# The second cross attention of a two-layer decoder: keys on the partitions for a second set of scores, maxima as extra contraction rows, sums from a column of ones

## The chip, the cores and the metric

One Trainium2 chip, all 8 cores. Each core computes 128 of the 1024 rows of the output; cores 0 to 3 take the first batch entry, cores 4 to 7 the second. Nothing is exchanged between cores. The metric is the device time of the slowest core in microseconds (us). Engine names are those of the profile: PE is TensorE's matrix multiplication, PEld its weight load, DVE is VectorE, ACT ScalarE, POOL GpSimd, SP SyncE, which only issues transfers here.

## The reference

```python
# x: (2, 512, 512), ctx: (2, 1024, 512), 16 heads of 32
x = x + self_attention0(layernorm(x))
x = x + linear_cross_attention(layernorm(x), ctx)
x = x + mixture_of_experts0(layernorm(x))
x = x + self_attention1(layernorm(x))
x = x + cross_attention1(layernorm(x), ctx)     # the part that is changed
x = x + mixture_of_experts1(layernorm(x))

def cross_attention1(x, context, ...):          # IMG_LEN = 257
    q     = rms_norm(linear(x, q_w, q_b), norm_q_w)              # heads of 32
    k     = rms_norm(linear(context[:, 257:], k_w, k_b), norm_k_w)
    v     = linear(context[:, 257:], v_w, v_b)                   # 767 text keys
    k_img = rms_norm(linear(context[:, :257], k_img_w, k_img_b), norm_k_img_w)
    v_img = linear(context[:, :257], v_img_w, v_img_b)           # 257 image keys
    out = attention(q, k_img, v_img) + attention(q, k, v)        # two softmaxes, added
    return linear(out, o_w, o_b)
```

Per core and head the part has 128 queries and 1024 keys, 257 of an image and 767 of a text, each group with a softmax of its own.

## The kernel before, in words

The program of each engine is written out by hand, in one order, stage after stage: A0, X0, F0 (layer 0), A1, X1, F1 (layer 1). Every engine runs its list in order, waiting on semaphores; nothing is moved by a planner. Matrix products in fp32r take each operand as a high and a low part; where the contraction is 32 long, three products (high by high, high by low, low by high) lie one above another in 96 contraction rows.

**Layout of X1.** A "stack" holds four heads' keys: 96 rows by four heads by 1024 keys. There are four stacks and two places for them (`K2S`: the tiles QS and KS), so stack m = 2 takes the place of stack 0 and m = 3 that of stack 1. Each stack comes by three transfers of 512 KB from an HBM tensor (`x1_sp_keys`, L2476), issued by SP once the last matmul that reads the place has ended. Queries (`Q2S`) lie in the tile XT for all heads.

**The loop over 16 heads in X1.** For head h PE makes the scores with queries on the partitions, two matmuls of 512 keys (`x1_pe_scores`, L2297). DVE takes the minimum of each key group (the queries carry a factor -1/sqrt(32), so it is the maximum's counterpart; L2400). ACT makes the exponentials with that minimum as its bias and their sums on the way (L2453). DVE takes reciprocals (L2407) and multiplies the probabilities, in place in SBUF (L2410). PE turns them, eight transposes of 128 by 128 (L460, as `turn`), ACT copies the turned ones out of PSUM (L2426), and once per two heads PE multiplies them by the values, 18 matmuls (L2321: nine key tiles, two heads; the key tile that holds both image and text is used twice, each time with the other group's values set to zero). All heads add up in one PSUM bank, with features on the partitions, ready as input of the output product (L443).

Scores of head h+2 are made ahead, before the turns of head h. `keep_warm` (L256) puts matmuls on zeros into places where PE would otherwise pause.

**Beside the loop** POOL splits the weights of the next stage into high and low parts: a CAST (L418) and then a subtraction (L432), for one weight chunk of 128 by 2048 after another, in the order X1o, F1h0, F1h1, F1h2, F1d0. SP's list is: stacks 0 and 1, chunks F1h0, F1d0, F1d1, stack 2, F1h1, stack 3, F1h2, F1h3, and, after the last values, F1h4 and the rest.

## Time and profile before

| | us |
|---|---|
| runs of the kernel before (3) | 752.95, 759.86, 760.67 |
| median | 759.86 |
| span of the profiled execution, slowest core (core 1) | 755.2 |
| spans of the eight cores | 745.2 to 755.2 |
| X1's loop on that core, from the first reduction of scores to the output product | 638.13 to 699.52 |

The page of the profile gives the profiled execution by its span, from the first to the last instruction of the slowest core; the runs' own times lie between 2.3 below it and 5.5 above it. Engine lines say how long an engine was busy and with how many instructions. A line of the timeline says when a group of like instructions began, how long it lasted, and in brackets how long the engine had been idle before it and what ended that; "issue" is idle time with no wait that the profile shows. `PEclk` in a table of windows is TensorE's granted clock as a share of 2.4 GHz. A matmul in fp32 shows as two records, so 18 matmuls read as x36.

### The profile page before, as it was taken

What the parts mean: (1) busy time and instruction counts of PE and PEld (TensorE: products, weight loads), DVE (VectorE), ACT (ScalarE), POOL (GpSimd) and SP (SyncE); (2) the same over time, 40 slices, a digit from 0 to 9 for tenths busy, and PEclk for the clock granted to TensorE, in tenths of its full rate; (3) what the DMA queues carried; (4) which work ended last, traced back from release to release, by engine and by line L of the source; (5) the groups of instructions that cost most, each with busy time, mean ns of one, the idle gap of its engine ahead of it and who ended that gap; (6) DMA issues with size and microseconds to landing.
All of it is one profiled execution on the core that took longest, in us unless ns stands there. A gap on an engine that the chain in (4) does not pass through costs nothing.

```text
span 755.2 us, 9217 instructions; the slowest of 8 cores (745.2 to 755.2 us)
## 1 busy us (share of the span) xinstructions
PE 621.8 (82%) x3151; PEld 461.5 (61%) x3151; DVE 526.2 (70%) x822; ACT 341.3 (45%) x533; POOL 199.0 (26%) x145
## 2 busy tenths in 40 slices
PE   7977989999998986869998998503846994869998
PEld 3854545678876764658866776402724471657676
DVE  6884357546368684679988999558538559895494
ACT  5022457602233251478767777311214603856482
POOL 5742113303142143000123331061045007170000
PEclk8988789999999998989999999955977997999999
DMA  7478587232041366999999999560294343750742
GB/s 200 128 239 207 141 237 238 61 84 85 1 139 36 107 158 190 264 316 341 327 324 332 331 336 311 177 203 0 87 259 156 80 88 112 176 160 1 279 139 70
DMA packets 53366, 134.45 MB, mean 178 GB/s; under 512 B 7032, under 2 KB 27032, under 8 KB 43720
## 3 DMA queue, kind: packets, MB, share of 16 engines
q1 hardware_dynamic: 46856, 103.71, 46.9%
q0 software_dynamic: 4304, 26.22, 10.5%
q10 hardware_dynamic: 2160, 3.93, 1.4%
q8 instruction: 26, 0.43, 0.2%
q14 instruction: 20, 0.16, 0.1%
HBM read 112.93 MB, written 19.66 MB: 176 GB/s over the span
## 4 chain that ended last, share of the span: by engine, by line
PE 41%; DMA 19%; DVE 15%; issue 12%; ACT 4%; POOL 4%; SPq 4%; POOLq 0%; DVEq 0%; ACTq 0%
PE PSUM L443 26%; DMA RAW<-weights_in 6%; DMA Q<-weights_in,more_i 3%; PE PSUM L460 3%; DMA RAW<-weights_in,more_i 2%; PE PSUM L766 2%; DMA QS<-MR 2%; DVE WR L432 2%; POOL f_rows_in L1394 2%; DMA ROW<-weights_in,more_i 2%; PE PSUM L732 2%; DVE XT L470 1%; PE PSUM L754 1%; DMA f_rows_out<-PB 1%; DVE WR L418 1%
## 5 line engine op out<-in xcount | busy, mean ns | idle before, releaser
L443 PE MATMUL PSUM<-WR,XT 128*128 128x512 f32 (+1 forms) x744 | 179.6, 394 | 10.4 <-DVE XT L470 9.4
L443 PEld LDWEIGHTS PSUM<-WR,XT 128*128 128x128 f32 x744 | 137.3, 193 | 41.7 <-issue 13.7
L432 POOL TENSOR_TENSOR WR<-RAW,WR 128x2048 fp32r<-128x2048 f32 (+1 forms) x21 | 71.5, 3413 | 68.7 <-DVE WR L418 68.3
L443 PE MATMUL PSUM<-WR,SRC 128*128 128x512 f32 x336 | 85.2, 408 | 4.5 <-DVE XT L470 3.6
L460 PE MATMUL PSUM<-ident,PB 128*128 128x128 f32 x300 | 47.9, 296 | 47.3 <-DVE PB L517 29.2
L443 PEld LDWEIGHTS PSUM<-WR,SRC 128*128 128x128 f32 x336 | 64.2, 196 | 19.2 <-issue 6.1
L460 PEld LDWEIGHTS PSUM<-ident,PB 128*128 128x128 f32 x300 | 37.3, 150 | 58.3 <-DVE PB L517 30.6
L465 ACT ACTIVATE XT<-PSUM 128x512 fp32r<-128x512 f32 x49 | 27.7, 597 | 62.4 <-PE PSUM L460 61.5
L815 DVE TENSOR_REDUCE nmx<-PSUM 128x1 f32<-128x384 f32 (+3 forms) x48 | 28.1, 598 | 34.3 <-PE PSUM L733 33.9
L443 PE MATMUL PSUM<-XT,WR 128*128 128x512 f32 x168 | 41.6, 409 | 4.7 <-issue 4.7
L432 DVE TENSOR_TENSOR WR<-RAW,WR 128x2048 fp32r<-128x2048 f32 (+1 forms) x22 | 44.3, 2030 | 0.0
L443 PE MATMUL PSUM<-KS,XT 128*128 128x512 f32 x168 | 41.2, 394 | 2.5 <-DVE XT L470 2.5
L425 ACT ACTIVATE WR<-RAW 128x2048 fp32r<-128x2048 f32 x18 | 34.4, 1911 | 17.5 <-DMA RAW<-weights_in 11.6
L526 POOL TENSOR_TENSOR rs<-rs,small 128x1 f32<-128x1 f32 x19 | 12.9, 681 | 110.1 <-DVE rs L505 95.4
L443 PEld LDWEIGHTS PSUM<-XT,WR 128*128 128x128 f32 x168 | 33.1, 199 | 12.3 <-issue 5.3
L443 PEld LDWEIGHTS PSUM<-KS,XT 128*128 128x128 f32 x168 | 30.9, 188 | 10.2 <-issue 4.0
L470 DVE TENSOR_TENSOR XT<-PSUM,XT 128x512 fp32r<-128x512 f32 x49 | 32.2, 682 | 5.3 <-ACT XT L465 5.0
L906 ACT ACTIVATE PB<-PSUM 128x512 f32<-128x512 f32 (+2 forms) x48 | 24.5, 522 | 24.6 <-PE PSUM L755 24.3
L732 PE MATMUL PSUM<-KS,QS 128*128 128x128 f32 (+3 forms) x64 | 26.3, 462 | 6.2 <-DMA KS<-k_hl 5.4
L256 PE MATMUL PSUM<-idle_rows 128*128 128x512 bf16 x99 | 30.2, 458 | 1.2 <-DVE idle_rows L2618 1.2
L754 PE MATMUL PSUM<-QS,KS 128*128 128x512 f32 (+3 forms) x64 | 25.1, 431 | 5.5 <-DMA QS<-MR 5.5
L397 POOL DMA_INDIRECT Q<-weights_in,more_i x5 | 7.3, 1469 | 82.5 <-DVE WR L432 77.8
(297 smaller groups left out, 1265.1 us busy)
## 6 DMA issues: line engine op xcount, KB each, us to landing
RAW<-weights_in SPq DMA_DIRECT2D x36, 1024.0 KB, 8.3
Q<-weights_in SPq DMA_DIRECT2D x6, 1024.0 KB
CT<-ctxT_in SPq DMA_DIRECT2D x17, 256.0 KB, 4.7
AO<-weights_in SPq DMA_DIRECT2D x4, 1024.0 KB, 9.0
ROW<-weights_in SPq DMA_DIRECT2D x4, 1024.0 KB, 10.2
f_rows_in<-idle_rows SPq DMA_DIRECT2D x2, 1920.0 KB, 11.2
QS<-f_rows_in SPq DMA_DIRECT2D x15, 256.0 KB, 10.6
f_rows_out<-PB ACTq DMA_DIRECT2D x15, 256.0 KB, 8.1
```

Source lines behind the costliest of these rows:

```text
L256: pe.matmul(PS[b], idle_rows[:, 0:P], idle_rows[:], start=True, stop=True)
L425: act.activation(slot_view(chunk)[:, 0, 0:blocks_of(chunk)], raw_place(chunk)[1], ACT.Copy).then_inc(*split_mark(hi_sem(chunk), chunk, None))
L432: eng.tensor_tensor(dst, raw_place(chunk)[1][:, :, cols], hi, ALU.subtract).then_inc(*split_mark(lo_sem(chunk), chunk, part))
L443: ins = pe.matmul(dst, lhs(l, kb), rhs(r, kb), start=first and kb == 0 and n == 0, stop=last and kb == blocks - 1 and n == 2)
L460: ins = pe.transpose(ps[:, g * P:(g + 1) * P], src[:, g * P:(g + 1) * P], ident[:])
L465: act.activation(dst, grid(bank(key)), ACT.Copy).then_inc(*mark("hi", key))
L470: v.tensor_tensor(dst, grid(bank(key)), hi.bitcast(F32), ALU.subtract).then_inc(*frees(key))
L732: pe.matmul(ps[:, first:first + n], QS[:, slot(x, jj), i * P:n], KS[:, slot(x, jj), 0:n], start=True, stop=False)
L754: pe.matmul(ps[:, cols], KS[:, slot(x, jj), k], QS[:, slot(x, jj), q], start=True, stop=False)
L766: ins = pe.matmul(bank(key)[64 * jj:64 * jj + 64, kt * P:S], V0[:, kt, 2 * x + jj, :], pb_slot(x, n)[:, score_cols(n, jj)], start=kt == 0, ...
L815: v.tensor_reduce(dst, src, AX.X, ALU.max).then_inc(*frees(key))
L906: act.activation(score_rows(n, pb_slot(x, n)), score_rows(n, bank(key)), ACT.Exp, scale=A0_SCALE).then_inc(*frees(key))
```

## The change

Only X1 is changed, with the size of a few helper tiles.

- **Scores are made twice.** First as before, with queries on the partitions (`x1_pe_max`, two matmuls of 512 keys, 96 rows), only for the minima. Then with keys on the partitions (`x1_pe_scores`): eight matmuls per head, 104 contraction rows, 128 keys by 128 queries each.
- **The minima go in as contraction rows 96 to 103.** DVE writes their negatives as a high and a low part (`x1_dve_minus`), for two heads at a time; PE turns them in one matmul (`x1_pe_rows`), ACT copies the eight rows above the queries (`x1_act_rows`). On the side of the keys the eight rows hold ones and zeros that pick head and key group (`x1_act_parts`, written once by eight ACT instructions at the start of X1 from a small tile `key_sel`). The exponential then has no bias, no sum, and writes the probabilities already turned.
- **The values get a 33rd column of ones** per head (`V2`), so that row 32 of each product is the sum of the exponentials. Image and text are accumulated apart, one PSUM bank for four heads. ACT copies it out (`x1_act_sums`), PE turns it back (`x1_pe_back`), DVE takes reciprocals, multiplies and adds the two groups (`x1_dve_out`), and at the end the result is turned and split as the input of the output product.
- **Gone** are the reciprocal and the multiplication of probabilities, the turns of them and the copies of the turned ones.
- The loop now runs over eight pairs of heads. The transfers of the key stacks are the same; SP issues stack m when the second scores of head 4m-5 are done, the last to read the place.

```diff
+        MAX_RING, KQ_RING, ROW_RING, SUM_RING, BACK_RING = (0, 1), (2, 3, 4), (5,), (6,), (7,)
+        PARTS = [(1, slice(IMG, SC)), (0, slice(0, IMG))]
+        PAIRS = NH // 2
+        STEPS1 = [(kt, kt, 0) for kt in range(SPLIT + 1)] + [(kt, kt + 1, 1) for kt in range(SPLIT, NC)]
...
+        def x1_pe_max(pe, h):
             m, i = divmod(h, 4)
...
             for j in range(2):
                 key = ("X1", "s", h, j)
...
+                pe.matmul(open_bank(pe, key, MAX_RING), Q2S[0:96, i, m * P:(m + 1) * P],
+                          K2S[m % 2][0:96, i, j * 512:(j + 1) * 512], start=True, stop=True).then_inc(*fills(key))
+        def x1_pe_rows(pe, p):
+            key = ("X1", "mt", p)
+            pe.wait_ge(*when("x1_ms", p))
+            pe.matmul(open_bank(pe, key, ROW_RING)[96:P, 0:P], MSX[:, p % 2, :].bitcast(F32), ident[:],
+                      start=True, stop=True).then_inc(*fills(key))
+        def x1_pe_scores(pe, h):
+            m, i = divmod(h, 4)
+            if h % 2 == 0:
+                pe.wait_ge(*freed(("X1", "mt", h // 2)))
+            if h in (0, 4):
+                pe.wait_ge(*when("key_part", h // 4))
+            for c in range(2):
+                key = ("X1", "t", h, c)
+                ps = open_bank(pe, key, KQ_RING)
+                for n in range(4):
+                    kt = 4 * c + n
+                    ins = pe.matmul(ps[:, n * P:(n + 1) * P], K2S[m % 2][:, i, kt * P:(kt + 1) * P],
+                                    Q2S[:, i, m * P:(m + 1) * P], start=True, stop=True)
+                ins.then_inc(*fills(key))
+        def x1_pe_values(pe, p, steps):
+            m, half = divmod(p, 2)
+            key = ("X1", "acc", m)
+            if 0 in steps:
+                if half == 0:
+                    open_bank(pe, key, SUM_RING)
+                if p == 0:
+                    pe.wait_ge(*when("x1_ones", 0))
+                for h in (2 * p, 2 * p + 1):
+                    for c in range(2):
+                        pe.wait_ge(*freed(("X1", "t", h, c)))
+            for n in steps:
+                kt, tile, part = STEPS1[n]
+                cols = slice(256 * half + P * part, 256 * half + P * part + P)
                 for j in range(2):
...
+                    ins = pe.matmul(bank(key)[64 * j:64 * j + 33, cols], V2[:, tile, 2 * p + j, :],
+                                    x1_probs(2 * p + j)[:, kt * P:(kt + 1) * P],
+                                    start=n in (0, SPLIT + 1), stop=n in (SPLIT, len(STEPS1) - 1))
+            if len(STEPS1) - 1 in steps:
+                ins.then_inc(*mark("x1_pv", p))
+        def x1_pe_back(pe, m):
...
+            for n in range(4):
+                ins = pe.transpose(ps[:, n * P:n * P + 97], SUMS[0:97, n * P:(n + 1) * P], ident[0:97, 0:97])
+            ins.then_inc(*fills(key))
...
-            keep_warm(pe, PAIR_RING, 9)
-            x1_pe_scores(pe, 0)
-            x1_pe_scores(pe, 1)
-            keep_warm(pe, PT_RING2, 9)
-            for i in range(NH + 2):
-                if i == NH + 1:
-                    keep_warm(pe, S_RING, 5)
-                if i + 2 < NH:
-                    x1_pe_scores(pe, i + 2)
-                if i >= 3 and i % 2:
-                    x1_pe_values(pe, i - 3)
-                elif i < 2:
-                    keep_warm(pe, PT_RING2, 3)
-                if i < NH:
-                    x1_pe_turns(pe, i)
-            keep_warm(pe, S_RING, 7)
-            pe.wait_ge(*freed(("X1", "acc")))
+            keep_warm(pe, MAX_RING, 9)
+            x1_pe_max(pe, 0)
+            x1_pe_max(pe, 1)
+            keep_warm(pe, KQ_RING, 5)
+            x1_pe_rows(pe, 0)
+            x1_pe_max(pe, 2)
+            keep_warm(pe, KQ_RING, 2)
+            early, late = range(0, 5), range(5, len(STEPS1))
+            for p in range(PAIRS + 1):
+                if p < PAIRS:
+                    x1_pe_scores(pe, 2 * p)
+                    if 2 * p + 3 < NH:
+                        x1_pe_max(pe, 2 * p + 3)
+                if p:
+                    x1_pe_values(pe, p - 1, early)
+                if p < PAIRS:
+                    x1_pe_scores(pe, 2 * p + 1)
+                    if 2 * p + 4 < NH:
+                        x1_pe_max(pe, 2 * p + 4)
+                    if p + 1 < PAIRS:
+                        x1_pe_rows(pe, p + 1)
+                if p:
+                    x1_pe_values(pe, p - 1, late)
+                if p >= 3 and p % 2:
+                    x1_pe_back(pe, p // 2 - 1)
+            x1_pe_back(pe, KB - 1)
+            keep_warm(pe, MAX_RING, 5)
+            pe.wait_ge(*when("x1_out", KB - 1))
+            turn(pe, ("X1", "oT"), OUT1, KQ_RING)
+            keep_warm(pe, MAX_RING, 6)
+            pe.wait_ge(*freed(("X1", "oT")))
...
+        def x1_dve_low(v, h):
+            for j in range(2):
+                v.wait_ge(*filled(("X1", "s", h, j)))
+            for part, cols in PARTS:
+                v.tensor_reduce(lowx[:, h, part:part + 1], x1_scores(h)[:, cols], AX.X, ALU.min).then_inc(
+                    *frees(("X1", "s", h, part)))
+        def x1_dve_minus(v, p):
...
+            least = lowx[:, 2 * p:2 * p + 2, :].rearrange("p h c -> p (h c)")
+            parts = MSX[:, p % 2, 0:8].rearrange("p (c l) -> p l c", l=2)
+            v.tensor_scalar(parts[:, 0, :], least, -1.0, None, ALU.mult).then_inc(*mark("v_step", ("x1_ms_hi", p)))
+            v.wait_ge(*when("v_step", ("x1_ms_hi", p)))
+            v.scalar_tensor_tensor(out=parts[:, 1, :], in0=least, scalar=-1.0, in1=parts[:, 0, :].bitcast(F32),
+                                   op0=ALU.mult, op1=ALU.subtract).then_inc(*mark("x1_ms", p))
+        def x1_dve_out(v, m):
+            key = ("X1", "back", m)
+            v.wait_ge(*filled(key))
+            r = zden[:, m % 2, 0:8].rearrange("p (a c j) -> p a c j", a=2, c=2)
+            turned = bank(key).rearrange("p (a c j f) -> p a c j f", a=2, c=2, j=2)
+            v.reciprocal(r, turned[:, :, :, :, 32]).then_inc(*mark("v_step", ("x1_rcp", m)))
+            v.wait_ge(*when("v_step", ("x1_rcp", m)))
+            for c in range(2):
+                ins = v.tensor_tensor(PART1[:, c, :].rearrange("p (a j f) -> p a j f", a=2, j=2), turned[:, :, c, :, 0:32],
+                                      r[:, :, c, :].unsqueeze(3).broadcast_to([P, 2, 2, 32]), ALU.mult)
+            ins.then_inc(*frees(key))
+            v.wait_ge(*freed(key))
+            v.tensor_tensor(OUT1[:, m * P:(m + 1) * P], PART1[:, 0, :], PART1[:, 1, :], ALU.add).then_inc(*mark("x1_out", m))
         def x1_dve(v):
             ln_stats(v, "X1", OWN)
+            v.tensor_copy(MSX, idle_rows[:, 0:64].rearrange("p (s n) -> p s n", s=2))
+            for tile in range(NC + 1):
+                name = {SPLIT: "img", SPLIT + 1: "txt"}.get(tile)
+                one = V2[:, tile, :, 32:33]
+                ins = v.tensor_copy(one, cs(name).unsqueeze(1).broadcast_to([P, NH, 1])) if name else v.memset(one, 1.0)
+            ins.then_inc(*mark("x1_ones", 0))
...
+            x1_dve_low(v, 0)
+            x1_query_lo(v, 2)
+            x1_dve_low(v, 1)
+            x1_dve_minus(v, 0)
+            x1_query_lo(v, 3)
+            x1_dve_low(v, 2)
+            for p in range(PAIRS):
+                if p + 1 < PAIRS:
+                    x1_dve_low(v, 2 * p + 3)
+                    x1_dve_minus(v, p + 1)
+                if p >= 4 and p % 2 == 0:
+                    x1_dve_out(v, p // 2 - 2)
+                if 2 * p + 4 < NH:
+                    x1_dve_low(v, 2 * p + 4)
+            x1_dve_out(v, KB - 2)
+            x1_dve_out(v, KB - 1)
+            turned_lo(v, ("X1", "oT"), XT[:, 1, :, 0:P], XT[:, 0, :, 0:P])
...
+        def x1_act_rows(act, p):
+            m, i = divmod(2 * p, 4)
+            key = ("X1", "mt", p)
+            act.wait_ge(*filled(key))
+            act.activation(XT[96:104, 0, i:i + 2, m * P:(m + 1) * P],
+                           bank(key)[96:104, 0:P].unsqueeze(1).broadcast_to([8, 2, P]), ACT.Copy).then_inc(*frees(key))
+        def x1_act_exp(act, h, c):
+            key = ("X1", "t", h, c)
+            act.wait_ge(*filled(key))
+            if h >= 4 and c == 0:
+                act.wait_ge(*when("x1_pv", h // 2 - 2))
+            act.activation(x1_probs(h)[:, c * 512:(c + 1) * 512], bank(key), ACT.Exp, scale=-1.0).then_inc(*frees(key))
...
+        def x1_act_parts(act):
...
+            for n, t in enumerate((QS, KS)):
+                dst = t[96:104, :, :].rearrange("p (i j c) n -> p i j (c n)", i=2, j=2)
+                for q in range(4):
+                    j, (lo, hi) = q // 2, ((0, IMG), (IMG, SC))[q % 2]
+                    ins = act.activation(dst[:, :, j, lo:hi],
+                                         key_sel[96:104, q:q + 1].unsqueeze(1).broadcast_to([8, 2, hi - lo]), ACT.Copy)
+                ins.then_inc(*mark("key_part", n))
         def x1_act(act):
+            x1_act_parts(act)
...
-                sp.wait_ge(*filled(("X1", "s", 4 * m - 5, 1)))
+                sp.wait_ge(*filled(("X1", "t", 4 * m - 5, 1)))
```

How the rows move. PE, from the matmul after which SP issues stack 2 to the first one that reads it. Before (heads 4 to 8; head 3, the one that SP waits for, stands three rows higher):

```order
L2297 MATMUL PSUM<-KS,XT 128x512 x2
L460 MATMUL PSUM<-ident,PB 128x128 x8
L2297 MATMUL PSUM<-KS,XT 128x512 x2
L2321 MATMUL PSUM<-PB,VB 32x128 x18
L460 MATMUL PSUM<-ident,PB 128x128 x8
L2297 MATMUL PSUM<-KS,XT 128x512 x2
L460 MATMUL PSUM<-ident,PB 128x128 x8
L2297 MATMUL PSUM<-KS,XT 128x512 x2
L2321 MATMUL PSUM<-X,VB 32x128 x18
L460 MATMUL PSUM<-ident,PB 128x128 x8
L2297 MATMUL PSUM<-QS,XT 128x512 x2
```

After (the first row is the second scores of head 3, for which SP waits; the last row is the maxima of head 8):

```order
L2328 MATMUL PSUM<-XT,QS 128x128 x8
L2306 MATMUL PSUM<-KS,XT 128x512 x2
L2313 MATMUL PSUM<-ident,MS 32x128
L2348 MATMUL PSUM<-PB,VB 33x128 x8
L2328 MATMUL PSUM<-XT,KS 128x128 x8
L2306 MATMUL PSUM<-KS,XT 128x512 x2
L2348 MATMUL PSUM<-PB,VB 33x128 x10
L2328 MATMUL PSUM<-XT,KS 128x128 x8
L2306 MATMUL PSUM<-QS,XT 128x512 x2
```

Between the two lay the scores of heads 4 to 7, four heads' turns and two sets of values; now there lie the maxima of heads 6 and 7, one matmul that turns minima, the second scores of heads 4 and 5 and, in two pieces, one set of values.

DVE, at the start of X1, from the statistics of the layer norm to its result. Before:

```order
L492 BN_STATS st<-X 128x6
L494 BN_AGGR mv<-st 128x2
L505 TENSOR_SCALAR rs<-mv 128x1
L432 TENSOR_TENSOR WR<-RAW,WR 128x4x128 x2
L512 TENSOR_SCALAR PB<-X,mv,rs 128x512
```

After:

```order
L496 BN_STATS st<-X 128x6
L498 BN_AGGR mv<-st 128x2
L509 TENSOR_SCALAR rs<-mv 128x1
L2460 CAST MS<-idle_rows 128x64
L2464 MEMSET VB 128x16 x2
L2464 COPY VB<-small 128x16 x2
L2464 MEMSET VB 128x16 x5
L436 TENSOR_TENSOR WR<-RAW,WR 128x4x128 x2
L516 TENSOR_SCALAR PB<-X,mv,rs 128x512
```

Ten small instructions have come between the statistics and the two subtractions. L505 and L509 are what POOL waits for, L512 and L516 are what PE waits for.

DVE in the loop, for two heads. Before:

```order
L2400 TENSOR_REDUCE low<-PSUM 128x1 x2
L2407 RECIPROCAL einv<-esum 128x2
L2410 TENSOR_SCALAR PB<-PB,einv 128x257
L2410 TENSOR_SCALAR PB<-PB,einv 128x767
L2400 TENSOR_REDUCE low<-PSUM 128x1 x2
L2407 RECIPROCAL einv<-esum 128x2
L2410 TENSOR_SCALAR PB<-PB,einv 128x257
L2410 TENSOR_SCALAR PB<-PB,einv 128x767
```

After:

```order
L2426 TENSOR_REDUCE nmx<-PSUM 128x1 x4
L2438 TENSOR_SCALAR MS<-nmx 128x4
L2440 SCALAR_TENSOR_TENSOR MS<-nmx,MS 128x4
L2426 TENSOR_REDUCE nmx<-PSUM 128x1 x4
L2438 TENSOR_SCALAR MS<-nmx 128x4
```

The large TENSOR_SCALARs on PB are gone; a small one, from the tile nmx to the tile MS, is new.

## Rows read from the trace of the kernel before

**Rows 1.** A window of core 1: X1's loop; the first line names the columns

```profile
core 1: us, PE busy (x) PEld busy (x) DVE busy (x) ACT busy (x) POOL busy (x), PEclk, DMA share, GB/s
643.20:698.00 54.80, 44.80 (x454) 35.42 (x453) 43.11 (x73) 35.46 (x88) 16.49 (x6) 0.94 0.45 116
```

**Rows 2.** Timeline, PE in one pair of heads: start, length, engine, line, work, idle before

```profile
655.57 1.89 PEld L2321 LDWEIGHTS PSUM<-X,VB 128*32 128x32 f32 x36 [0.36 <-issue]
657.66 0.85 PEld L460 LDWEIGHTS PSUM<-ident,PB 128*128 128x128 f32 x8 [0.20 <-issue]
658.51 0.71 PE L2297 MATMUL PSUM<-QS,XT 96*128 96x512 f32 x2
659.06 1.04 PE L460 MATMUL PSUM<-ident,PB 128*128 128x128 f32 x8
661.49 1.89 PEld L2321 LDWEIGHTS PSUM<-PB,VB 128*32 128x32 f32 x36 [0.36 <-issue]
```

**Rows 3.** DVE's multiplications (a group, then the timeline) and POOL's weight splits

```profile
L2410 DVE TENSOR_SCALAR PB<-PB,einv 128x257 f32<-128x257 f32 (+1 forms) x32 | 24.9, 821 | 0.6
671.52 5.94 DVE L2410 TENSOR_SCALAR PB<-PB,einv 128x257 f32<-128x257 f32 x2
672.54 4.51 POOL L432 TENSOR_TENSOR QS<-RAW,QS 128x2048 fp32r<-128x2048 f32 x1
657.41 0.88 DVE L2410 TENSOR_SCALAR PB<-PB,einv 128x257 f32<-128x257 f32 x2
```

**Rows 4.** Stage A0: a small TENSOR_SCALAR of DVE at 120.1, and POOL

```profile
L821 DVE TENSOR_SCALAR MS<-nmx x1: 1096/1096/1096, 120.1 to 120.1; 128x8 fp32r<-128x8 f32 x1
116.61 4.55 POOL L432 TENSOR_TENSOR WR<-RAW,WR 128x2048 fp32r<-128x2048 f32 x1
```

**Rows 5.** Small instructions of DVE (groups), and ACT's pause at X1's start (timeline)

```profile
L1051 DVE MEMSET VB<- 128x16 f32 x1 | 0.1, 72 | 0.0
L1216 DVE CAST router_w<-router_raw 128x32 fp32r<-128x32 f32 x2 | 0.3, 168 | 0.0
616.61 0.60 ACT L465 ACTIVATE XT<-PSUM 128x512 fp32r<-128x512 f32 x1 [12.34 <-PE PSUM L460]
```

**Rows 6.** Timeline at the start of the loop

```profile
633.28 1.19 PE L2297 MATMUL PSUM<-QS,XT 96*128 96x512 f32 x2 [6.12 <-DVE XT L2362]
638.13 1.29 DVE L2400 TENSOR_REDUCE low<-PSUM 128x1 f32<-128x257 f32 x2
```

**Rows 7.** Timeline, weight loads of fp32r with eight moving columns (stage F1)

```profile
708.46 1.41 PEld L443 LDWEIGHTS PSUM<-router_w,XT 128*128 128x128 f32 x12 [1.13 <-DVE XT L470]
```

**Rows 8.** Stacks 2 and 3: timeline and times to landing (last: an earlier stack)

```profile
644.35 0.72 PE L2297 MATMUL PSUM<-QS,XT 96*128 96x512 f32 x2
645.11 1.27 SPq L2476 DMA_DIRECT2D QS<-k_hl  x3
QS<-k_hl SPq DMA_DIRECT2D x1, 512.0 KB, 10.1
655.67 1.33 SPq L2476 DMA_DIRECT2D KS<-k_hl  x3
KS<-k_hl SPq DMA_DIRECT2D x1, 512.0 KB, 10.8
672.63 0.71 PE L2297 MATMUL PSUM<-KS,XT 96*128 96x512 f32 x2
QS<-k_hl SPq DMA_DIRECT2D x1, 512.0 KB, 9.0
```

**Rows 9.** Windows after a pause of PE of 4.2 us that ends at 677.5

```profile
676.00:678.00 2.00, 0.48 (x2) 0.48 (x3) 2.00 (x3) 0.00 (x0) 2.00 (x2) 0.50 0.00 0
682.00:684.00 2.00, 2.00 (x26) 1.72 (x23) 1.64 (x4) 0.00 (x0) 0.00 (x0) 0.82 0.00 0
```

**Rows 10.** Timeline from the last values to the output product

```profile
698.07 0.60 ACT L2456 ACTIVATE XT<-PSUM 128x512 fp32r<-128x512 f32 x1 [2.53 <-PE PSUM L2321]
699.52 3.02 PE L443 MATMUL PSUM<-WR,XT 128*128 128x512 f32 x12
```

147 lines of the change are left out of this document (57 added, 90 removed).

## The prediction

> **What bounds the kernel now.** X1's loop takes 54.8 us of a span of 755.2. The table of windows says first that nothing in it is full: PE is busy 44.8, DVE 43.1, ACT 35.5, with the clock granted at 0.94 [rows 1]. So I went to the timeline of two heads. From one set of values to the next is 661.49 - 655.57 = 5.92 us [rows 2]. PE's own work in them, from the starts of neighbouring groups: two pairs of score matmuls at 0.55 (658.51 to 659.06), two times eight transposes at 1.04, and values 1.89, together 5.1; the rest is the chain of scores, DVE, ACT, PE, ACT that each head goes through. What a reader should see next is DVE: its multiplications on PB are busy 24.9 us, although a head's two take 0.88, and 16 x 0.88 = 14.1. The missing 10.8 us lie where POOL's subtraction runs beside them: the two that begin at 671.52 last 5.94 and end when POOL's TENSOR_TENSOR ends (672.54 + 4.51 = 677.05) [rows 3]. PE then has no work, and the clock is down to 0.50 at 676 and back at about 682.7 (0.82 over the window 682 to 684) [rows 9]. Finally the transfers: stack 2 is issued at 645.11 as soon as head 3's scores end (644.35 + 0.72), its third part is issued last (about 645.9) and takes 10.1 more, so the stack is there at 656.0. It is first read at 658.51, 13.4 after head 3's scores. Stack 3 is issued at 655.67, there at about 656.6 + 10.8 = 667.4, read at 672.63 [rows 2, 8]. Today they are hidden by 2.5 and 5.2 us.
>
> **Edits that cost nothing or little.** ACT's eight instructions for the constant rows cover 514 or 1534 elements in a partition; at 0.60 per 512 they take at most 4 x 0.6 + 4 x 1.8 = 9.6 us, inside ACT's pause of 12.34 before X1's first copy [rows 5]. Without that pause they would delay the layer norm. The stride of 33 in the values adds nothing that I count. Ten small instructions of DVE come between the layer norm's statistics and its result, behind which POOL had been done: seven MEMSETs at 0.072 and three copies at 0.168 [rows 5] make **+1.0** (0.5 to 1.6), since all of X1's start is one chain. POOL's splits start with that chain, so the four query copies wait for POOL as they did, and the first reduction begins 1.0 later than 638.13 [rows 6].
>
> **PE's price for two heads.** Second scores: 16 matmuls with a fresh weight tile and only 128 moving columns; the nearest row is 12 loads in 1.41, 0.118 each [rows 7]; I take 0.122, 1.0 per head. Maxima 0.55 per head, values 1.9 as before. In rows 2 PE's weight loads stand idle 0.36 before a set of values and 0.20 after it, without a wait; part of the first is the stream of the scores before. I charge 0.35 for each going to narrow outputs and back. There are two or three such goings now instead of one (early values; rows of minima and late values), so a pair costs 2.0 + 1.1 + 1.9 + 0.9 = **5.9**, and 0.45 more where sums are turned back. DVE needs about 2 x 1.29 for reductions [rows 6] and 0.4 for the minima's rows, ACT four exponentials at 0.6 and a small copy, 2.9: both fit inside.
> The Trainium skill's page "TensorEngine Tiling (Array Packing)", section "Tiling Modes", says that changing the tiling mode drains TensorE. By that rule every change of width costs and a pair is 5.9; without it a pair would be 5.0, and the sum below about 4 us less over the pairs that count.
>
> **The step that decides: stacks 2 and 3.** SP now issues stack 2 after head 3's *second* scores, and maxima run a pair ahead. Between the two PE has (the order rows of PE) maxima of heads 6 and 7, one matmul of minima, 18 values, second scores of heads 4 and 5: 1.1 + 0.3 + 1.9 + 2.0 + 0.6 for widths = **5.9 us**. The stack needs 656.0 - 645.07 = **10.9** [rows 8] and the transfers and the F1h1 load issued behind them are the same. So PE reaches head 8's maxima 5.0 too early and stands, with rows, late values and second scores of the next pair queued behind them; DVE and ACT run dry after it. The same repeats for stack 3 between heads 7 and 12. Behind stack 2 in SP's queue stand F1h1, stack 3, F1h2 and F1h3; the last split by POOL, F1d0's, would then end near 702, before F1 begins, so nothing else is late. Two pauses of 5 us are longer than the 4.2 us after which rows 9 show half clock for 5.2 us; I charge 2.3 for each (half speed over 4.6).
> The bounds of a stack's time: 9.8 (the first stack, third part issued 0.8 after the first, 9.0 to landing) and 11.7 (stack 3, 667.4 - 655.67) [rows 8].
>
> **The sum**, from the first reduction to the output product, today 699.52 - 638.13 = 61.4 [rows 6, 10]:
> - until the first second scores 6.1: reduction 1.3, maxima at half clock 1.3 (1.19 in rows 6), five warming matmuls 2.1, minima's rows 0.3, maxima and two warmers 1.1;
> - pair 0, without values, bound by DVE's reductions, 4.8; then 4.1 to the end of head 3's second scores;
> - stack 2: 10.9;
> - 6.1 of work and 2.3 of clock until head 7's second scores end: 8.4;
> - stack 3: 10.9;
> - the rest of pair 4 2.0, pair 5 6.35, pair 6 5.4, pair 7 4.9, last values 2.1, clock 2.3: 23.0; and 1.2 for POOL. The small TENSOR_SCALAR that makes the minima's rows does wait for POOL: one of its kind took 1.096 at 120.1 and ended as POOL's TENSOR_TENSOR did (116.61 + 4.55) [rows 4]. F1h2's split starts after head 11's second scores and meets the minima of pair 7; earlier meetings lie under the stacks' waits. Bounds 0 and 4.5. The large multiplications, and their 10.8 us, are gone, but PE would stand for the stacks in that time anyhow;
> - the end: today 1.45, from ACT's copy at 698.07 to 699.52 [rows 10]; now ACT's copy 0.6, four turns 0.7, DVE's four small steps 1.4 (no row shows them; between 4 x 0.17 [rows 5] and 4 x 0.65, half of the 1.29 in rows 6), four turns 0.8, ACT 0.7, DVE 0.8 and a hand-over 0.3: 5.3.
>
> Total 74.7, that is 13.3 more, and 1.0 in front: **+14.3**. F1 is not shortened: its first loads start with the last values as before. 755.2 + 14.3 = 769.5 for the span. The median of the runs is 4.7 above the span of the profile; with it the forecast is **774**.
>
> **Rivals.**
> 1. *The stacks land in time, no wait* (0.15). For it: three parts of 512 KB in 10.9 us are only 144 GB/s, so something else than the amount may set the time. Against it: in all three cases shown the third part took 9.0 us or more from its issue [rows 8]. It decides from 5.9 us on. Then: 6.1 + 4.8 + 5 x 5.9 + 0.9 + 5.4 + 4.9 + 2.1 + 5.3 + 3 for POOL = 62.0, +1.0 in front: +1.6, 761, not slower by what can be told.
> The page "SBUF — State Buffer" of the Trainium skill, section "Summary: rules for kernel authors", gives about 358 GB/s for transfers from HBM; by that estimate the 1.57 MB take 4.4 us and this rival wins. The trace speaks against it with 10.9.
> 2. *The stacks land in time and PE's pair is near 5.1*, since the weight loads and widths hide better than charged; 7 x 0.8 less than rival 1 and no meeting with POOL: 752. For it: 10.8 us of waits for POOL do leave the path. I give 0.07.
> 3. *Values of 33 columns no longer run two at a time.* Today's values go to two column groups and each costs 0.105; if 33 columns took the array one after the other, 80 values behind stack 3, 18 between the stacks and 10 before would each add 0.11: +12 on the forecast, 786. Against it: the 64-column values of stage A0 are not slower. 0.08.
> 4. *The waits are there, but cost less*: pauses end sooner (9.8) and the clock holds: 2.2 + 4.6 less, 767. This belongs to the forecast's own range.
>
> **Chances and range.** The bounds with no row to settle them (two stack times -2.2 to +1.6, clock -4.6 to +1, POOL -1.2 to +3.3, the end -0.7 to +1.2, front -0.5 to +0.6) rarely all fall on one side; I take -10 to +10. Forecast, with rival 4 in it: 0.70, own range 764 to 784. Rival 1 0.15, rival 2 0.07, rival 3 0.08. About 1% either way (7.6 us, so 752.3 to 767.5) is what can be told from no change. Slower: 0.70 less a tenth of it that falls under 767.5, plus rival 3: 0.71. Same: 0.15 + 0.07 = 0.22. Faster: rival 2, 0.07. The range 758 to 785 takes in rival 1's value and most of the forecast's, and leaves out rivals 2 and 3.
>
> **What the profile of the changed kernel would show.** PE waiting for a DMA ahead of L2306 twice, 4 to 6 us each, with the stack's transfers landing 10 to 12 after the second scores of heads 3 and 7, and a granted clock of 0.5 after both. Pairs of 5.9 from the other stretches. L2438 near 0.17, but some at 1 to 4.5 beside L436 on POOL. 5.3 from the last values to the output product. The first reduction at 639.1. If instead PE waits nowhere for key_stack, the decisive step is wrong; if pairs are 7.8, rival 3 holds.

## The result: slower by 2.4%

The changed kernel takes **778.06 us** in the median of 4 runs (772.14 to 779.79), the kernel before 760.26 (4 runs, 752.95 to 765.64): a ratio of 1.0244, 95% interval 1.0195 to 1.0294. The forecast was 774, in the case that it called the likeliest. The profiled run took 778.95, its longest span is core 1's. Ratios here and below leave out slow executions, in which as a rule the cores of one die ran at a lower clock, and which every kernel has; this left four of ten runs with pauses filled, and two of four each with more idle matmuls alone and with dense turns.

Two cores in the list of spans and clocks (before: 755.2 and 745.6):

```profile
core 1: 777.2 us, clock 0.881
core 2: 752.8 us, clock 0.914
```

Core 1's loop, first reduction to output product, in the table of windows: start and end, length, busy time of PE, PEld, DVE, ACT and POOL, granted clock, DMA share, GB/s. First as a whole of the kernel before (61.4 us, to set beside [rows 1]), then of the kernel after, then after in stretches:

```profile
638.10:699.50 61.40, 51.30 (x473) 38.18 (x473) 48.30 (x83) 39.78 (x98) 16.49 (x6) 0.91 0.40 104
...
636.10:721.40 85.30, 74.99 (x500) 53.82 (x500) 32.69 (x68) 25.51 (x46) 16.20 (x6) 0.67 0.32 89
...
636.10:643.00 6.90, 5.42 (x14) 2.10 (x14) 4.01 (x10) 0.38 (x1) 0.00 (x0) 0.50 0.00 0
643.00:656.00 13.00, 12.53 (x59) 9.81 (x57) 5.58 (x12) 3.96 (x7) 0.00 (x0) 0.50 0.01 2
656.00:668.50 12.50, 11.38 (x63) 8.38 (x62) 2.91 (x6) 3.36 (x6) 0.00 (x0) 0.50 0.74 170
668.50:680.00 11.50, 11.48 (x72) 8.09 (x74) 4.04 (x7) 3.74 (x7) 6.41 (x2) 0.58 0.11 44
680.00:689.40 9.40, 4.76 (x55) 3.86 (x49) 3.16 (x10) 2.28 (x4) 0.00 (x0) 0.94 0.99 222
689.40:698.00 8.60, 8.60 (x50) 5.85 (x50) 2.91 (x6) 2.77 (x5) 0.00 (x0) 0.50 0.45 186
698.00:717.00 19.00, 17.24 (x182) 13.97 (x180) 8.40 (x14) 7.10 (x13) 9.79 (x4) 0.90 0.00 1
```

The reader should see two things. DVE has lost 15.6 us of work and ACT 14.3, and it helps nothing: PE is busy 75 of 85 us. And from 643 to about 678 PE hardly pauses (12.53 of 13.00, 11.38 of 12.50, 11.48 of 11.50) although its clock is at 0.50, its lower level, which it had before the loop. In 680 to 689.4 it is the other way round: full clock, and PE idle for half of the stretch.

The timeline of PE and SP on core 1 around the two stacks (start, length, engine, line, work, idle before):

```profile
654.99 1.97 PE L2328 MATMUL PSUM<-XT,QS 104*128 104x128 f32 x8
656.99 1.27 SPq L2588 DMA_DIRECT2D QS<-k_hl  x3
...
663.12 2.35 PE L2348 MATMUL PSUM<-PB,VB 128*33 128x128 f32 x20
665.40 1.97 PE L2328 MATMUL PSUM<-XT,KS 104*128 104x128 f32 x8
668.52 1.22 PE L2306 MATMUL PSUM<-QS,XT 96*128 96x512 f32 x2 [1.15 <-DMA QS<-k_hl]
...
674.95 2.35 PE L2348 MATMUL PSUM<-PB,VB 128*33 128x128 f32 x20
677.23 1.50 PE L2328 MATMUL PSUM<-XT,KS 104*128 104x128 f32 x8
...
680.85 1.09 PE L2328 MATMUL PSUM<-XT,QS 104*128 104x128 f32 x8
681.77 0.68 PE L2306 MATMUL PSUM<-QS,XT 96*128 96x512 f32 x2
682.38 1.29 PE L2348 MATMUL PSUM<-PB,VB 128*33 128x128 f32 x20
683.60 1.11 PE L2328 MATMUL PSUM<-XT,QS 104*128 104x128 f32 x8
689.35 1.22 PE L2306 MATMUL PSUM<-KS,XT 96*128 96x512 f32 x2 [4.64 <-DMA KS<-k_hl]
```

Both waits are there. Head 8's maxima follow the issue of stack 2 by 668.52 - 656.99 = 11.5 us; yet PE waited only 1.15, because at half clock its work in between had grown from 5.9 to 10.4. A head's second scores take 1.97 at half clock and 1.09 at full, twenty matmuls of values 2.35 and 1.29. On the other cores the waits (stack 2, stack 3) were 4.0 and 4.1, 4.8 and 5.1, 3.8 and 3.5, 4.0 and 3.4, 2.9 and 1.9, 3.8 and 2.3; core 0 had one, of 3.6. Their loops take 71.5 to 82.9 us at clocks of 0.76 to 0.88; before, all eight took 60.2 to 62.8 at 0.88 to 0.93.

### The profile page after: what moved, and what is told of

Read it like the earlier page. It is cut to its first block, busy times and chain, and to the rows that moved or that the text cites. A ratio compares the mean times of both kernels' runs of the same rounds, so it can differ in the third digit from the quotient of the medians.

```text
span 777.2 us, 9204 instructions; the slowest of 8 cores (752.8 to 777.2 us)
## 1 busy us (share of the span) xinstructions
PE 644.5 (83%) x3178; PEld 476.7 (61%) x3178; DVE 512.9 (66%) x817; ACT 335.6 (43%) x489; POOL 195.6 (25%) x145
## 4 chain that ended last, share of the span: by engine, by line
PE 48%; DMA 17%; DVE 15%; issue 11%; POOL 3%; ACT 3%; SPq 2%; POOLq 0%; DVEq 0%; ACTq 0%
PE PSUM L447 27%; DMA RAW<-weights_in 3%; PE PSUM L464 3%; DMA KS<-k_hl 3%; PE PSUM L770 2%; DMA RAW<-weights_in,more_i 2%; PE PSUM L736 2%; PE PSUM L2328 2%; DVE WR L436 2%; POOL f_rows_in L1398 2%; DMA Q<-weights_in,more_i 1%; DMA AO<-weights_in,more_i 1%; DMA QS<-k_hl 1%; PE PSUM L2348 1%; PE PSUM L758 1%
## 5 line engine op out<-in xcount | busy, mean ns | idle before, releaser
L464 PE MATMUL PSUM<-ident,PB 128*128 128x128 f32 x172 | 30.2, 306 | 38.5 <-DVE PB L521 27.4
L469 ACT ACTIVATE XT<-PSUM 128x512 fp32r<-128x512 f32 x50 | 28.4, 596 | 59.3 <-PE PSUM L464 58.2
L464 PEld LDWEIGHTS PSUM<-ident,PB 128*128 128x128 f32 x172 | 22.9, 157 | 45.8 <-DVE PB L521 28.8
L2426 DVE TENSOR_REDUCE nmx<-PSUM 128x1 f32<-128x767 f32 (+1 forms) x32 | 20.6, 686 | 41.5 <-PE PSUM L2306 41.5
L736 PE MATMUL PSUM<-KS,QS 128*128 128x128 f32 (+3 forms) x64 | 25.5, 449 | 11.1 <-DMA KS<-k_hl 10.4
L2519 ACT ACTIVATE PB<-PSUM 128x512 f32<-128x512 f32 x32 | 18.8, 597 | 30.6 <-PE PSUM L2328 30.3
L736 PEld LDWEIGHTS PSUM<-KS,QS 128*128 128x128 f32 x64 | 14.6, 230 | 24.4 <-issue 12.8
## 6 DMA issues: line engine op xcount, KB each, us to landing
f_rows_in<-idle_rows SPq DMA_DIRECT2D x2, 1920.0 KB, 11.6
```

The costliest lines, as they stand in the source:

```text
L464: ins = pe.transpose(ps[:, g * P:(g + 1) * P], src[:, g * P:(g + 1) * P], ident[:])
L469: act.activation(dst, grid(bank(key)), ACT.Copy).then_inc(*mark("hi", key))
L736: pe.matmul(ps[:, first:first + n], QS[:, slot(x, jj), i * P:n], KS[:, slot(x, jj), 0:n], start=True, stop=False)
L2426: v.tensor_reduce(lowx[:, h, part:part + 1], x1_scores(h)[:, cols], AX.X, ALU.min).then_inc(*frees(("X1", "s", h, part)))
L2519: act.activation(x1_probs(h)[:, c * 512:(c + 1) * 512], bank(key), ACT.Exp, scale=-1.0).then_inc(*frees(key))
```

## The experiments

**Theory W**: the two stack waits are the loss. **Theory C**: the clock is the loss; PE now sets the pace, so each stretch at half clock costs its whole length again. **Theory P**: a pair costs PE more than 5.9 us at full clock. Later C splits: **S**, pauses ahead of the loop make the clock fall, and **M**, the loop's own mix of short matmuls does. Loops are given from the first reduction to the output product, over the eight cores of the profiled run.

### No loads of stacks 2 and 3

```diff
-            if i == 0:
+            if i == 0 and m < 2:
                 pe.wait_ge(*when(f"key_stack{m % 2}", (m, 2)))
...
-                x1_sp_keys(sp, m)
```

> The changed kernel without the loads of stacks 2 and 3 (12 heads' keys are never brought in: heads 8 to 15 are scored against stacks 0 and 1 again); all other work stands. In the changed kernel the six cores with two waits of PE for these stacks waited 3.4 to 5.1 us at each, 4.8 to 9.9 us together. Theory W (the two waits are the loss): 7 to 9 us come back, ratio to before 1.012 to 1.015, and if the waits also hold the clock down, 12 or more come back, ratio at or under 1.01. Theory C (the clock is the loss: half speed from the pause ahead of the loop until deep into it, whatever the loads do): only the waits' own time comes back on cores that are at full clock, and on a core as slow as core 1 some 5 us of its 20; ratio 1.015 to 1.02, granted clock of the loop still 0.67 to 0.85. Theory P (a pair of heads costs PE more than 5.9 us at full clock): ratio 1.015 or more with the clock of the loop at 0.9.

Measured: ratio 1.0168 (1.0042 to 1.0295). No wait for a DMA is left. Six loops take 63.4 to 67.8 us at clocks of 0.80 to 0.88, two 75.9 and 77.3 at 0.72 and 0.69. The best and the worst core in the table of windows:

```profile
629.50:692.90 63.40, 57.21 (x500) 42.01 (x500) 34.99 (x67) 25.03 (x46) 14.09 (x5) 0.88 0.14 50
...
637.20:714.50 77.30, 71.02 (x501) 51.49 (x501) 35.02 (x67) 25.42 (x46) 14.12 (x5) 0.69 0.13 44
```

Same instructions, no wait for memory, 14 us apart: theory C, and since the slowest core sets the time, one core is enough. P falls: the best loop is 2 to 3 us above before's.

But this run is not the changed kernel less its two waits. In SP's list the load of F1h1 stands behind stack 2; without that stack it is issued early, so POOL's third split starts before the loop, and DVE's casts of the queries stretch to the ends of its two operations. Core 3:

```profile
616.23 13.20 DVE L2413 CAST XT<-SRC 32x512 fp32r<-32x512 f32 x4
629.24 4.56 POOL L436 TENSOR_TENSOR WR<-RAW,WR 128x2048 fp32r<-128x2048 f32 x1
630.78 3.29 DVE L2413 CAST XT<-SRC 32x512 fp32r<-32x512 f32 x1
630.90 1.19 PE L2306 MATMUL PSUM<-QS,XT 96*128 96x512 f32 x2 [6.69 <-DVE nmx L2426]
636.02 0.41 PE L2313 MATMUL PSUM<-ident,MS 128*32 128x128 f32 x2 [1.77 <-DVE MS L2440]
```

In the changed kernel the four casts take 11.6, the fifth 0.42, PE's pause is 5.09 and the last wait is absent. All eight cores show the same, some 4.5 us of new delay at the start, so the ratio understates what the two waits are worth.

### More idle matmuls ahead of the loop; and both edits

```diff
-            keep_warm(pe, MAX_RING, 9)
+            keep_warm(pe, MAX_RING, 35)
             x1_pe_max(pe, 0)
+            keep_warm(pe, KQ_RING, 20)
             x1_pe_max(pe, 1)
```

> The changed kernel with 26 more idle matmuls ahead of the first maxima's scores and 20 between those of head 0 and head 1, so that PE has no pause of 6.24 and 5.09 us there; the loads of the stacks stand. Theory C: the loop starts at full clock, its granted clock rises from 0.67-0.88 to 0.9 and above, the waits for stacks 2 and 3 grow to about 5 us each (10.9 from issue to landing against 5.9 of PE's work), and 3 to 8 us come back: ratio 1.012 to 1.018. Theory W: nothing comes back beyond 1 us, since what PE saves it waits for at the two stacks: ratio 1.022 to 1.027. If the warmers themselves are in the way (a read of the first scores delayed), the first reduction starts later than 25 us after the last product of the stage before.

> Both edits: no loads of stacks 2 and 3 (left out as in the run before) and no pause of PE ahead of the loop. What is left is the loop by itself: first reduction to second scores 6.1, eight turns of 5.9 less what the first lacks, tail 4.5 to 5.3. Theory C and W together: loop of 62 to 66 us, ratio 1.00 to 1.005. Theory C alone (waits were paid by the slow clock anyway): this equals the run with warmers alone within 0.3%. Theory P: loop of 70 or more at a granted clock of 0.9, ratio 1.012 or more.

Measured: with the idle matmuls (the warmers) alone 776.98 in the median, as the changed kernel (no ratio was formed); waits of up to 5.4 us, loops of 70.0 to 84.6. With both edits 1.018 (1.0086 to 1.0274): four loops of 63.5 to 66.5 at 0.85 to 0.89, four of 75.8 to 77.3 at 0.71 to 0.73. The warmers filled the first pause, but further on 1.3 and 0.9 us were left with the warmers alone, and with both edits, where POOL's third split comes early again, 2.9 and 1.8 to 3.3. On every core of both the clock fell within some 13 us of the first reduction. So the warmers did not do what they were for, and C's expectation of a held clock missed.

### Control: the same warmers in the kernel before

> Control: the kernel before with the same 26 and 20 more idle matmuls at its own two pauses (6.12 and 3.73 us). Its pairs are set by DVE, PE and ACT together at 5.9 us, and its clock is back at 642, so theory C expects the same to 0.3% faster (up to 2 us: the stretch of 633 to 642 at full instead of half clock, 3.40 us of 9 warmers and 1.19 of the scores). A gain over 0.5% would say that the pause costs the kernel before as well, and that the clock is no part of the difference between the two.

Measured: 0.9976 (0.9928 to 1.0024). The pause at the start costs the kernel before nothing that can be told.

### A third place for a stack

Stack 2 goes to the first weight slot, free once X1q's last product is done, and stack 3 to stack 0's place; F1's weights move one slot on.

```diff
-        F1_SLOTS = [2, 0, SLOTS, SLOTS + 1]
+        F1_SLOTS = [2, SLOTS + 1, 0, SLOTS]
...
-        K2S = [... for t in (QS, KS)]
+        K2S = [... for t in (QS, KS, WR[:, 0].rearrange("p h k n -> p (h k) n"))]
...
+            elif m == 2:
+                sp.wait_ge(*filled(last_use["X1q"]))
+                sp.wait_ge(*when("key_stack0", (0, 2)))
             else:
-                sp.wait_ge(*filled(("X1", "t", 4 * m - 5, 1)))
+                sp.wait_ge(*filled(("X1", "t", 3, 1)))
```

> The changed kernel with all its work, and a third place for a stack of keys: stack 2 is loaded into the first weight slot as soon as the last product that reads it is done (about 622), stack 3 into the place of stack 0 after head 3's second scores (about 657, needed at about 680). No wait of PE for a stack is left. Theory W + C (waits of 4.8 to 9.9 us a core, and on top a clock that falls at the start of the loop for 12 to 40 us and differs from core to core): as in the kernel without the loads, loops of 63 to 68 us on cores at a clock of 0.8 and more, 75 to 78 on a core or two that stay at half clock long, ratio 1.010 to 1.018. Theory W alone: all cores at 63 to 66, ratio 1.00 to 1.008. If the early load or the four more key rows delay the query casts or ACT, the first reduction comes later than before by 1 us or more.

Measured: **1.0075** (1.0028 to 1.0121), 764.09 us in the median of 10. No wait for a DMA; loops of 61.3 to 67.1 at 0.82 to 0.92, and one of 73.3 at 0.74. With all its work this kernel is 1.7% faster than the changed one, so the two waits were two thirds of the loss. It also came out faster than the run without the loads, which waits for them as little: here the casts take 11.6 again and the pause is 5.09, so the start lacks that run's 4.5 us of delay. That run's interval holds 1.0075 too.

### Third place with three pauses filled, and with dense work in each turn

The first has 44, 30 and 18 idle matmuls at the start in place of 9, none and 5; the second leaves the start alone and adds

```diff
+                if p < PAIRS:
+                    keep_warm(pe, BACK_RING, 4)
```

> The same with idle matmuls in all three pauses of PE ahead of the first second scores: 44, 30 and 18 in place of 9, none and 5 (with 35, 20 and 5 pauses of 2.86 and 3.11 us were left, and the clock fell on every core there). Theory S (the clock falls because of the pauses at the start): no fall at 636 to 656, every core's loop at a clock of 0.95 and above and 62 to 65 us long, ratio 1.00 to 1.006. Theory M (the clock falls because of the loop's own mix of 128 column matmuls, busy or not): it falls all the same once the first turns begin, granted clock of the loops 0.7 to 0.9, ratio 1.012 to 1.02.

> The third place, and in each of the eight turns four idle matmuls of 512 columns (0.21 us each at full clock, 0.43 at half). Theory M: the denser mix lets the clock recover sooner; the price is 4 x 0.21 x 8 = 6.8 us at full clock, and cores that would stay at half clock for 25 to 40 us recover, so loops of 70 to 73 on every core, and the longest is shorter than the 76 to 78 of the third place alone. Theory S (only the pauses count): clocks as in the third place alone, 0.7 to 0.9, and loops longer by 7 to 10: 71 to 75 on good cores, 85 on bad ones, ratio 1.025 and above.

Measured: pauses filled 1.0059 (0.9985 to 1.0132). Six loops of 63.5 to 64.8 at 0.95 to 0.97, two of 74.1 at 0.82. The clock still fell on every core, but for 4 to 17 us instead of 12 to 36, and these loops are not shorter than the 61.3 to 62.6 of the third place at 0.88 to 0.92: the warmers held up the first turns (the first second scores come 8.9 us after the first reduction on core 1, and 6.8 on core 3 of the third place). Dense turns: seven loops of 64.6 to 66.9 at 0.92 to 0.96, one of 72.7 at 0.83, whose clock stayed at 0.50 over its first 20 us in spite of them; no ratio was formed, the two runs that count took 758.12 and 761.97. Theory S alone falls with the first, and the second gave seven cores the higher clock for what it costs: M gains. One reservation: the dense turns also shorten PE's last wait for the minima from 1.72 to 0.76 us, a wait that matters below.

### Third place, second scores as long matmuls

```diff
-                for n in range(4):
+                for n in range(2):
                     kt = 4 * c + n
-                    ins = pe.matmul(ps[:, n * P:(n + 1) * P], K2S[m % 3][:, i, kt * P:(kt + 1) * P],
-                                    Q2S[:, i, m * P:(m + 1) * P], start=True, stop=True)
+                    ins = pe.matmul(ps[:, :], K2S[m % 3][:, i, kt * P:(kt + 1) * P],
+                                    Q2S[:, i, m * P:(m + 1) * P].unsqueeze(1).broadcast_to([104, 4, P]), start=True, stop=True)
```

> The third place, and a head's second scores made as four matmuls of 512 columns in place of eight of 128 (key tiles 0, 1, 4 and 5 alone, each written over its bank four times wide; tiles 2, 3, 6 and 7 are left out). A head's second scores streamed 1024 columns with eight weight loads in 1.0 us at full clock; these stream 2048 columns with four loads in 0.9 to 1.0, so PE's time of a pair stays at 5.5 to 5.9. Theory M: the clock of the loop is 0.9 and above on all eight cores, loops of 61 to 65 us, ratio 1.00 to 1.006. Theory S: it falls at the start as with the short ones and stays low 12 to 40 us, clocks 0.7 to 0.9, ratio 1.01 to 1.02.

Measured: **0.9975** (0.9929 to 1.0021), and all eight loops at 59.7 to 61.8 with clocks of 0.92 to 0.96. Core 0's timeline, then its loop, and for comparison the worst loop of the third place with short ones:

```profile
658.03 1.20 PE L2325 MATMUL PSUM<-XT,WR 104*128 104x512 f32 x4
...
626.30:686.10 59.80, 54.14 (x436) 35.70 (x436) 33.43 (x67) 24.86 (x46) 16.32 (x6) 0.96 0.31 96
...
631.70:705.00 73.30, 67.52 (x500) 48.66 (x501) 33.33 (x67) 25.25 (x46) 16.23 (x6) 0.74 0.24 73
```

A head's four long matmuls take 1.20 at full clock, its eight short ones 1.11. PE has as much to do and the same pause of 5.09 at the start, and no core stays at half clock for long. That is theory M, as far as one replacement can show it: the edit makes the matmuls longer and halves the weight loads, and which of the two counts it doesn't say.

### The fourth corner: two places, long matmuls

> The fourth corner of the square: the changed kernel as it is (two places, stacks 2 and 3 loaded after head 3's and head 7's second scores), but with a head's second scores as four matmuls of 512 columns in place of eight of 128 (half of the key tiles left out). It has the waits without the low clock. If the two losses add up, as the third place with long matmuls (0.9975) and with short ones (1.0075) say: the clock of the loop 0.9 and above, waits of 4 to 5.5 us at both stacks on every core, loops of 69 to 72 us, ratio 1.009 to 1.014. If the waits are what makes the clock fall, it is 0.7 to 0.85 here too, loops of 75 and more on several cores, ratio 1.018 and above. If the low clock had only covered the waits, 1.020 and above as well, but at a clock of 0.9.

Measured: 1.0163 (1.0098 to 1.0227); clocks 0.86 to 0.91, waits of 2.6 to 6.3 at both stacks on all cores, loops of 70.5 to 76.1. So the waits alone don't bring the clock down to 0.67 or 0.77. The square of ratios:

| second scores | two places, with waits | third place, without |
|---|---|---|
| eight of 128 columns | 1.0244 | 1.0075 |
| four of 512 columns | 1.0163 | 0.9975 |

The waits are worth 1.7% and 1.9%, the mix 0.8% and 1.0%. Each ratio is good to some 0.5% and a difference of two to some 0.7%: the waits' part is clear of that, the mix's is about as large as it, and that the two simply add is likely, not shown. What speaks for the mix more strongly is the clock of the loops.

### POOL's splits held until the queries are cast

The first reduction starts late in both kernels: DVE's four casts of the queries last 11.6 us beside POOL's splits. Third place, and the kernel before as a control, each with

```diff
+            pool.wait_ge(*when("query_lo", 3))
             for chunk in ("X1o", "F1h0", "F1h1", "F1h2", "F1d0"):
```

> The third place, and POOL's splits of X1o and F1h0 held until DVE's query casts are done. In both kernels four of these casts of 0.42 us take 11.6 us, since each one ends with a POOL operation of 2.1 or 4.5 us. Without them the first reduction starts some 10 us earlier (2 us after the last combining of the queries in place of 12). POOL's 27 us of splits then lie in the loop, where DVE has two small operations a pair that can meet them (0.17 becomes up to 1.4 in the changed kernel, more if it meets a whole 4.5) and PE needs their result one turn later. Expected: 7 to 9 us less than the third place alone (764), so 755 to 758, ratio 0.994 to 0.999; PE's pause at the start is shorter, and the clock of the loop no lower. If the stalls move into the loop whole (five of 4.5 us on DVE's path), nothing comes back: ratio 1.005 to 1.01.

> Control: the kernel before with the same hold. Its first reduction moves forward by 10 us too, but its loop has 32 divisions of DVE of 0.44 us on the path that sets the pair (5.92), each of which can meet a POOL operation: the one at 671 cost 5.06 us. Two more casts and two more subtractions of POOL now lie in the loop (13 us of POOL). Expected: 10 us gained at the start and 6 to 12 given back in the loop, ratio 0.995 to 1.003. A ratio of 0.99 would say that DVE's stalls at POOL's operations cost the loop little and that the start alone counts.

Measured: third place 0.9987 (0.9946 to 1.0028), before 0.9996 (0.9968 to 1.0024). DVE's casts, in the timeline of the changed kernel and of the third place with the hold:

```profile
624.50 11.60 DVE L2413 CAST XT<-SRC 32x512 fp32r<-32x512 f32 x4
...
627.99 1.73 DVE L2410 CAST XT<-SRC 32x512 fp32r<-32x512 f32 x4
```

In the kernel before with the hold, the group of multiplications and the reductions' first and last start on core 1 (without the hold: 24.9 us [rows 3], and 638.1 to 688.0):

```profile
L2410 DVE TENSOR_SCALAR PB<-PB,einv 128x257 f32<-128x257 f32 (+1 forms) x32 | 34.0, 1104 | 0.6
...
L2400 DVE TENSOR_REDUCE low<-PSUM x32: 408/682/949, 617.7 to 679.3; 128x1 f32<-128x257 f32 x16, 128x1 f32<-128x767 f32 x16
```

The kernel before takes the ten microseconds and gives them back: 9.1 us more of multiplications, 61.6 from first to last reduction in place of 49.9. The changed loop has no such multiplications and keeps 0.9%, about 7 us. But six of its loops take 71.3 to 71.9 and two 64.4 to 64.5. Core 0, DVE beside POOL, PE behind them, and the window after:

```profile
678.76 4.54 POOL L433 TENSOR_TENSOR WR<-RAW,WR 128x2048 fp32r<-128x2048 f32 x1
...
681.96 1.37 DVE L2435 TENSOR_SCALAR MS<-nmx 128x4 fp32r<-128x4 f32 x1 [0.19 <-DVE nmx L2423]
683.36 0.93 DVE L2437 SCALAR_TENSOR_TENSOR MS<-nmx,MS 128x4 fp32r<-128x4 f32 x1
...
684.35 0.41 PE L2310 MATMUL PSUM<-ident,MS 128*32 128x128 f32 x2 [1.72 <-DVE MS L2437]
...
684.00:696.00 12.00, 11.65 (x90) 9.50 (x92) 3.80 (x9) 3.96 (x7) 2.65 (x2) 0.57 0.01 1
```

PE waited 1.72 for the minima, and in the next 12 us the granted clock was 0.57 although it had 11.65 us of work. That points to the next kernel.

### POOL's splits between the minima

```diff
-            for chunk in ("X1o", "F1h0", "F1h1", "F1h2", "F1d0"):
+            for chunk, p in (("X1o", 1), ("F1h0", 2), ("F1h1", 5), ("F1h2", 7), ("F1d0", 7)):
+                pool.wait_ge(*when("x1_ms", p))
```

and 12, 6 and 7 idle matmuls at the start in place of 9, none and 5.

> The third place, and each split of POOL started right behind a pair's minima have left DVE (X1o behind pair 1's, F1h0 behind pair 2's, F1h1 behind 5's, F1h2 and F1d0 behind 7's), so that its 6.4 us end before or just after the next pair's two small operations, 5.7 us later; and 3, 6 and 2 more idle matmuls in PE's three short pauses at the start. With the splits only held (0.9987) PE waited up to 3.27 us for minima that DVE finished late behind a POOL operation at 640, and 1.72 at 682.6, and right behind these two waits the granted clock fell, for 8 to 20 us at the start and on six cores for 12 us at 684. Expected if such a wait is what makes it fall: no wait of PE for minima over 0.7 us, no fall at 684, loops of 61 to 65 us on nearly all cores at a clock of 0.88 and above, 748 to 753, ratio 0.984 to 0.994. Rival, that it falls by itself in this mix: loops of 64 to 72 as with the splits only held, ratio 0.996 to 1.002. Risk: F1h2 and F1d0 end at about 694 in place of 687 and F1h1's load is issued some 10 us later; if the layer behind then waits for weights, the gain is given back after the loop.

Measured: **0.9851** (0.9789 to 0.9913), 748.2 us in the median of 6. It computes all that the kernel before does and is faster than both. Six loops of 61.1 or 61.2, two of 59.0 and 59.3, clocks of 0.92 to 0.97, none falls in its second half. Core 0's window around the last pair's minima (DVE's at 677.9), and the loops of cores 1 and 7:

```profile
674.00:686.00 12.00, 12.00 (x150) 10.12 (x148) 5.24 (x14) 5.87 (x11) 7.53 (x4) 1.00 0.21 87
...
625.50:686.60 61.10, 58.10 (x508) 42.07 (x506) 32.49 (x67) 29.96 (x52) 29.04 (x10) 0.92 0.48 134
627.20:686.20 59.00, 55.16 (x509) 39.94 (x507) 35.11 (x67) 29.90 (x52) 29.10 (x10) 0.97 0.49 136
```

POOL does 29 us of splits in this loop with no wait of PE for minima of over 0.5 us, but for one of 0.83 on core 7. How much of the gain is the gates' and how much the 11 idle matmuls' was not measured apart.

The expectation held for the second half only. In the first half the clock still falls on every core, on seven of them for 6 to 10 us, and no wait longer than 0.70 stands before it. Core 0, PE's last wait before the fall, and the window:

```profile
639.11 0.70 PE L2303 MATMUL PSUM<-KS,XT 96*128 96x512 f32 x2 [0.70 <-DVE nmx L2424]
...
640.00:652.00 12.00, 11.53 (x69) 8.58 (x68) 5.13 (x8) 4.10 (x8) 11.55 (x4) 0.57 0.37 110
```

The late wait can be counted. In seven of the other kernels (the changed one, without the loads, with more idle matmuls, with both edits, and the third place alone, with pauses filled and with the splits held) PE waits 1.72 us for the last pair's minima, 55 times over their cores: the clock then fell to 0.50 for more than 6 us in 24 of these, for less than 4 us in 4, and not at all in 27. In the two kernels with matmuls of 512 columns the wait is 1.66 us on all 16 cores: no long fall, 3 short ones. With the wait cut to 0.76 us (dense turns) or gone (this kernel) none of 16 cores fell there. So such a wait comes before each late fall, the mix makes it long, and which cores fall stays open.

## Why the prediction came out as it did

The direction and the mechanism of the two waits were right, one term, the clock's, was far too small. The sum beside core 1's loop:

| step | predicted | core 1 |
|---|---|---|
| to the first second scores | 6.1 | 6.8 |
| to the end of head 3's second scores | 8.9 | 13.9 |
| stack 2, to head 8's maxima | 10.9 | 11.6 |
| to the end of head 7's second scores | 8.4 | 10.1 |
| stack 3, to head 12's maxima | 10.9 | 10.8 |
| the rest, with POOL | 24.2 | 27.6 |
| the end | 5.3 | 4.5 |
| sum | 74.7 | 85.3 |

- **The clock is the step that failed.** "I charge 2.3 for each (half speed over 4.6)", after each stack, and half clock only for the first maxima at the start. On core 1 it was 0.50 or near it from before the loop to 678, ahead of any stack wait. Of the 10.6 us missed, 5.7 lie before stack 2 is even issued (0.7 in the first row, 5.0 in the second). Behind stack 3 the charge was too small as well: half clock was put at 4.6 us, and the clock was 0.50 for the 8.6 us from 689.4 to 698.0. In the kernel before the same pause [rows 6] was harmless, which I took as a price: there PE has 51 of 61 us to do, with slack; here it sets the pace. On cores with more luck the sum is close or too high: core 2 took 71.5, the mean of eight is 78.5.
- **The stacks** were right: 11.6 and 10.8 against 10.9, and the third place shows that taking the waits away is worth 1.7%. The statement "PE reaches head 8's maxima 5.0 too early" holds about for the cores that were near full clock (waits for stack 2 of up to 4.8), not for core 1.
- **PE's pair** was near. From the pieces at full clock: second scores 0.92 twice, maxima 0.61 twice, values 1.22 and 0.99, minima's rows 0.34, together 5.6 against 5.9; at half clock 674.95 - 663.12 less the wait of 1.15, 10.7. The Trainium skill's page "TensorEngine Tiling (Array Packing)", section "Tiling Modes", has TensorE drained where the mode changes: the pair is 0.6 above the 5.0 that was given for no such drains, but 0.34 of this is the matmul of the minima's rows, which the 5.0 leaves out. The 0.3 that is left is what the values took more than was charged (2.21 against 1.9); it has room for drains and doesn't single them out. The 0.9 charged for them was too much. Rival 3 (values one after the other) is out.
- **The front** was charged +1.0; from DVE's L509 to the layer norm's result it is 1.67 against 1.28, so +0.4: the ten small instructions overlap. ACT's key rows took 7.8 in its pause of 12 and delayed nothing. The first reduction came at 636.14 all the same, not at 639.1, since core 1 reached the layer norm (L509) 2.4 us earlier in this execution.
- **POOL**: charged 1.2, one wait of 1.72 at 707.08. What was not charged is the low clock behind it (0.60 from 708 to 712).
- **Rivals 1 and 2**, the stacks in time: not the case; built as a kernel, the third place, rival 1's forecast was 761, and 764 was measured. The Trainium skill's page "SBUF — State Buffer", section "Summary: rules for kernel authors", gives about 358 GB/s from HBM; the trace disagrees for these transfers, which fill 32 partitions each: 1.57 MB in 11.5 us, 137 GB/s, and 170 with the weight load behind them (656.0 to 668.5).
- That the sum came within 4 us of the median owes something to chance: it left out some 10 us of clock on the slowest core, and core 1's loop began 2.0 us earlier than before where 1.0 later was forecast, and the forecast added 4.7 from span to median where 0.9 was measured.
